# Attention stacks kept in SBUF in 32-row groups, row maxima added by matmul

**Profiler page.** The page is one execution under the profiler, slowest core; times in us unless marked ns, Lnnn a source line. Parts: engine busy times, 40 slices in busy tenths (PEclk is TensorE's granted clock), DMA queues, the critical chain, the costliest instruction groups (busy, mean ns, idle before and its releaser), DMA issues.

```text
span 509.7 us, 6887 instructions
## 1 busy us (share of the span) xinstructions
PE 393.5 (77%) x2304; PEld 281.8 (55%) x2304; DVE 319.7 (63%) x474; ACT 170.2 (33%) x302; POOL 147.3 (29%) x115
## 2 busy tenths in 40 slices
PE   0769979674724849476674849898989999999995
PEld 0524437231323636354453636556868888888885
DVE  6898999998715537283645546976764444444445
ACT  2300002552200536253443525644434234234231
POOL 6754797633330000020202020644313014022010
PEclk9998997877955779596968787999999999999999
DMA  7811200022545223342524263133003102012002
GB/s 244 283 31 32 51 12 0 0 71 96 122 116 176 58 69 70 80 86 60 100 59 94 62 145 78 24 95 90 24 1 109 38 34 89 21 38 71 0 0 82
DMA packets 24215, 37.10 MB, mean 73 GB/s; under 512 B 3816, under 2 KB 19312, under 8 KB 23040
## 3 DMA queue, kind: packets, MB, share of 16 engines
q1 hardware_dynamic: 22144, 35.22, 25.5%
q10 hardware_dynamic: 2048, 1.58, 1.0%
HBM read 28.05 MB, written 8.49 MB: 72 GB/s over the span
## 4 chain that ended last, share of the span: by engine, by line
PE 51%; DVE 19%; DMA 18%; SPq 6%; issue 2%; ACT 2%; POOL 1%; ACTq 1%; DVEq 0%; POOLq 0%
DMA QS<-mT 14%; PE PS L1161 6%; PE PS L1259 6%; PE PS L1260 6%; PE PS L1261 6%; PE PS L1175 5%; PE PS L1145 4%; SPq L232 3%; DMA C<-ctx_in 3%; DVE XN L683 3%; PE PS L1275 3%; PE PS L1277 3%; PE PS L1276 3%; PE PS L1065 2%; PE PS L1066 2%
## 5 line engine op out<-in xcount | busy, mean ns | idle before, releaser
L864 DVE TENSOR_REDUCE negm<-PS 128x4 f32<-128x1024 f32 x64 | 77.2, 1223 | 79.8 <-PE PS L1145 78.0
L432 ACT ACTIVATE KVP<-PS 128x512 f32<-128x512 f32 x128 | 73.1, 599 | 122.1 <-PE PS L1161 119.8
L1161 PE MATMUL PS<-QS,KS 128*128 128x256 f32 x256 | 63.4, 346 | 52.5 <-DMA QS<-mT 52.2
L1161 PEld LDWEIGHTS PS<-QS,KS 128*128 128x128 f32 x256 | 44.1, 218 | 66.3 <-issue 38.3
L630 POOL TENSOR_TENSOR KS<-C,QS 128x768 fp32r<-128x768 f32 x17 | 31.8, 1868 | 106.4 <-ACT QS L471 105.8
L1145 PE MATMUL PS<-KS,QS 128*128 128x256 f32 x256 | 48.6, 321 | 14.6 <-DMA KS<-ak_dram 10.2
L1259 PE MATMUL PS<-HI,QS 128*128 128x512 f32 x136 | 53.5, 393 | 0.0
L1260 PE MATMUL PS<-LO,QS 128*128 128x512 f32 x136 | 53.3, 392 | 0.0
L1261 PE MATMUL PS<-HI,KS 128*128 128x512 f32 x136 | 52.9, 389 | 0.0
L977 DVE TENSOR_TENSOR KVP<-KVP,PS 128x512 f32<-128x512 f32 x34 | 23.3, 685 | 45.4 <-PE PS L1261 45.4
L1145 PEld LDWEIGHTS PS<-KS,QS 128*128 128x128 f32 x256 | 42.1, 228 | 17.4 <-issue 10.6
(11 more groups left out here) (161 smaller groups left out, 657.1 us busy)
## 6 DMA issues: line engine op xcount, KB each, us to landing
C<-wpack_in SPq DMA_DIRECT2D x17, 448.0 KB, 3.2
QS<-q_dram SPq DMA_DIRECT2D x16, 256.0 KB
KS<-k_dram SPq DMA_DIRECT2D x32, 128.0 KB
T<-kpad_in SPq DMA_DIRECT2D x16, 128.0 KB, 3.0
o_dram<-osb SPq DMA_DIRECT2D x32, 64.0 KB, 2.1
T<-o_dram SPq DMA_DIRECT2D x8, 256.0 KB, 11.9
q_dram<-HI SPq DMA_DIRECT2D x2, 768.0 KB, 16.1
X<-x_in SPq DMA_DIRECT2D x2, 512.0 KB, 5.4
```

The source lines that it names most:

```text
L432: act.activation(EXPS[q][:, 512 * g:512 * g + 512], PS[:, 4 + g % 2, :], ACT.Exp).then_inc(S["p_done"], 1)
L864: dve.tensor_reduce(negm[:, j % 2, hb:hb + 4, half], banks(tile_bank(j, k), 2).rearrange("p (h s) -> p h s", h=4), AX.X, ALU.max, negate=T ...
L1161: last = mm(PS[:, 4 + g % 2, k * L:(k + 1) * L], KS[j][:, g, k * 128:(k + 1) * 128], QS[j][:, g, :], start=True, stop=True)
```

**Starting point.**

- time, median of 3 runs: 510.9 us (509.57 to 511.81)
- span of the profiled execution: 509.7 us, within the three times
- PE busy: 393.5 us (77%)
- DVE busy: 319.7 us (63%)
- ACT busy: 170.2 us (33%)
- POOL busy: 147.3 us (29%)
- moved by DMA: 37.10 MB in 24215 packets
- chain that ended last, by engine: PE 51%, DVE 19%, DMA 18%, SP queue 6%
- first and last score (L1161): 167.4 and 342.0 us
- granted PE clock, 170 to 180 us and 180 to 190 us: 0.95 and 0.73
- granted PE clock, 320 to 360 us: 1.00

**Task.**

```python
def _L1_xattn_ref(target, source, target_mask, source_mask, Wq, bq, Wk, bk, Wv, bv):
    ...
    q = jnp.einsum('oc,bct->bot', Wq, target) + bq[None, :, None]
    k = jnp.einsum('oc,bcs->bos', Wk, source) + bk[None, :, None]
    v = jnp.einsum('oc,bcs->bos', Wv, source) + bv[None, :, None]
    q = q.reshape(b, HEADS, HEAD_DIM, t)
    ...
    dot = jnp.einsum('bhdt,bhds->bhts', q, k) / math.sqrt(HEAD_DIM)
    mask = target_mask[:, :, :, None] * source_mask[:, :, None, :]
    dot = mask * dot - (1.0 - mask) * NEG
    amap = jax.nn.softmax(dot, axis=-1) * mask
    out = jnp.einsum('bhts,bhds->bhdt', amap, v)
    return out.reshape(b, HEADS * HEAD_DIM, t)

x = x + tanh(g_xattn[0]) * _L0_xattn_ref(_layernorm(x), ...)      # long convolution mixer
x = x + tanh(g_ffn[0]) * _L0_ffn_ref(_layernorm(x), ...)          # quantised layer
x = x + tanh(g_xattn[1]) * _L1_xattn_ref(_layernorm(x), ctx, mask, mask, ...)
x = x + tanh(g_ffn[1]) * _L1_ffn_ref(_layernorm(x), ...)          # routed experts
```

**Modification.** q and k no longer go through DRAM. Their weights are permuted so that four heads lie in the four 32-row groups of a stack, and 64 KB transfers from SBUF to SBUF fill all four stacks once (two batches in each). The matmuls of scores and maxima take 30 rows of one group. The split maxima are written by GpSimd into columns of NM; add_max adds them to q in PSUM by matmuls with the identity, and ScalarE copies the sum to Q2, which the scores read. weigh sums all 16 heads of a batch in one PSUM bank, numerators in its left half and denominators in its right, with v spread into 32-column blocks by GpSimd, so that one eviction (take_ov) brings them where GpSimd adds them to x. The loops over units are unrolled.

```diff
+        Q2 = sb("Q2", [128, 2, 2, L], f32r)
+        NM = sb("NM", [128, 2, 2, 2, 128], f32r)
...
@@ SyncE
-            with sp.Fori(1, NH0 // 4) as i:
-                load_T(i)
...
+            load_T(1)
             sp.wait_ge(S["aux_out"], 32)
+            sp.wait_ge(S["zeroed"], 4)
+            for j in range(4):
                 for dst, src in ((QS, aq_dram), (KS, ak_dram)):
+                    for g in range(4):
+                        rows = src[:, 2 * j:2 * j + 2, :].rearrange("r b t -> r (b t)").unsqueeze(1).to_broadcast([6, 4, 2 * L])
+                        sp.dma_start(dst[j][32 * g + 24:32 * g + 30, :, :, :].bitcast(f32), rows).then_inc(S["aux_in"], 16)
+                if j % 2:
+                    load_T(2 + j // 2)
+            def stack(dst, parts, src, j, done):
+                for r in parts:
+                    for g in range(4):
+                        rows = src[32 * g:32 * g + 32, 512 * j:512 * j + 512].bitcast(f32)
+                        sp.dma_start(dst[j][32 * g + 8 * r:32 * g + 8 * r + 8, :, :, :].bitcast(f32), rows).then_inc(done, 16)
+            for j in range(4):
+                sp.wait_ge(S["k_hi"], j + 1)
+                stack(KS, (0, 1), KHI, j, S["k_in"])
+                sp.wait_ge(S["k_lo"], j + 1)
+                stack(KS, (2,), KLO, j, S["k_in"])
+            for j in range(4):
+                sp.wait_ge(S["q_hi"], j + 1)
+                stack(QS, (0, 2), row(HI[:, :, :]), j, q_in[j])
+                sp.wait_ge(S["q_lo"], j + 1)
+                stack(QS, (1,), row(LO[:, :, :]), j, q_in[j])
...
@@ ScalarE
+            def take_q2(o):
+                act.wait_ge(S["aux_ps"], o + 1)
+                need(act, "e_ps", 8 * (o - 1))
+                act.activation(Q2[:, o % 2, :, :].rearrange("p a l -> p (a l)"), PS[:, 7, :], ACT.Copy).then_inc(S["q2_done"], 1)
+            def take_ov(b):
+                act.wait_ge(S["pv_done"], 4 * b + 4)
+                need(act, "x3_done", 3 * (b - 1) + 1 if b > 1 else 0)
+                act.activation(OV[b % 2], PS[:, 6, :], ACT.Copy).then_inc(S["ov_done"], 1)
...
@@ GpSimd
+            def negate_max(o):
+                pool.wait_ge(S["s_used"], 4 * o + 4)
+                need(pool, "aux_ps", o - 1)
+                src = negm[:, o % 2, :, :, :]
+                rows = NM[:, o % 2, :, :, :].rearrange("p a h (g r) -> p a g h r", r=32)
+                after(pool, pool.tensor_copy(rows[:, :, :, :, 28], src), "nm_done", 2 * o + 1)
+                pool.tensor_tensor(rows[:, :, :, :, 29], src, rows[:, :, :, :, 28].bitcast(f32), ALU.subtract).then_inc(S["nm_done"], 1)
...
@@ VectorE
+            def maximum(o, p):
+                dve.wait_ge(S["s_ps"], 4 * o + p + 1)
...
+                dve.tensor_reduce(negm[:, o % 2, p // 2, g:g + 2, :], banks(g, 2).rearrange("p (g h s) -> p g h s", g=2, h=2),
                                   AX.X, ALU.max, negate=True).then_inc(S["s_used"], 1)
...
@@ TensorE
+            def max_pair(o, p):
...
+                need(pe, "s_used", 4 * o + p - 1)
+                for half in range(2):
+                    for g in (2 * (p % 2), 2 * (p % 2) + 1):
+                        rows = slice(32 * g, 32 * g + RQ)
+                        last = mm(PS[:, g, half * L:(half + 1) * L], QS[j][rows, a, b2, half * 128:(half + 1) * 128],
+                                  KS[j][rows, a, b2, :], start=True, stop=True)
                 last.then_inc(S["s_ps"], 1)
+            def add_max(o):
...
+                mm(PS[:, 7, :], identr[:, :], QS[j][:, a0:a0 + 2, b2, :], start=True, stop=False, skip_group_check=True)
+                for a in range(2):
+                    for half in range(2):
+                        c = a * L + half * 128
+                        last = mm(PS[:, 7, c:c + 128], NM[:, o % 2, a, half, :], identr[:, :], start=False, stop=(a + half == 2), skip_group_check=True)
+                last.then_inc(S["aux_ps"], 1)
+            def score(o, i):
...
+                need(pe, "p_done", 8 * o + i - 1)
+                rows = slice(32 * g, 32 * g + RQ)
                 for k in range(2):
+                    last = mm(PS[:, 4 + i % 2, k * L:(k + 1) * L], KS[j][rows, a0 + a, b2, k * 128:(k + 1) * 128],
+                              Q2[rows, o % 2, a, :], start=True, stop=True)
                 last.then_inc(S["e_ps"], 1)
+            def weigh(o, a):
...
                 for k in range(2):
+                    for part in range(2):
+                        for g in range(4):
+                            w = VZ[b % 2][:, k, g, 32 * q:32 * q + 32] if part == 0 else sums[:, 32 * q:32 * q + 32]
+                            last = mm(PS[32 * g:32 * g + 32, 6, part * L:(part + 1) * L], w, PR[4 * a + g][:, k * L:(k + 1) * L],
+                                      start=(first and k == 0 and part == 0), stop=(q == 3 and k == 1), skip_group_check=True)
                 last.then_inc(S["pv_done"], 1)
+            def octet(o, between=None):
...
+                score(o, 0)
+                score(o, 1)
+                ahead(0)
+                score(o, 2)
+                if o > 0:
+                    weigh(o - 1, 1)
+                score(o, 3)
+                ahead(1)
+                score(o, 4)
+                score(o, 5)
...
+                if o + 1 < NO:
+                    add_max(o + 1)
+                ahead(2)
+                score(o, 6)
+                weigh(o, 0)
+                score(o, 7)
+                ahead(3)
```

More of the change, by code:

```diff
@@ L74, in flamingo_program @@
         LO = sb("LO", [128, B, L], f32r)
[L75 to L80, removed]
+        VA = sb("VA", [128, 2 * B, 128])
+        QS = [sb(f"QS{j}", [128, 4, 2, L], f32r) for j in range(4)]
+        KS = [sb(f"KS{j}", [128, 4, 2, L], f32r) for j in range(4)]
+        Q2 = sb("Q2", [128, 2, 2, L], f32r)
+        NM = sb("NM", [128, 2, 2, 2, 128], f32r)
+        negm = sb("negm", [128, 2, 2, 4, 2])
+        identr = sb("identr", [128, 128], f32r)
+        W3P = sb("W3P", [128, 2, 128])
+        sums = sb("sums", [128, 160])
         osb = sb("osb", [128, 2, 4, L])
@@ L112, in flamingo_program @@
         HH = [osb[:, 0, 2 * r:2 * r + 2, :].rearrange("p a l -> p (a l)") for r in range(2)]
[L113 to L118, removed]
+        WHI = [flat(QS[r][:, :, :, :])[:, 0:WCOLS] for r in range(4)]
+        WLO = [flat(KS[r][:, :, :, :])[:, 0:768] for r in range(4)]
+        HHI = [flat(QS[r][:, :, :, :])[:, 1024:1536] for r in range(2)]
+        HLO = [flat(KS[r][:, :, :, :])[:, 1024:1536] for r in range(2)]
+        CBT = [flat(QS[t][:, :, :, :])[:, 1536:2048] for t in range(2)]
+        ZR = flat(KS[0][:, :, :, :])[:, 1536:2048]
         R1, R2 = (QF[:, c:c + 256].rearrange("p (b i j) -> p b i j", b=B // 2, i=NE) for c in (1536, 1792))
@@ L231, in store_part @@
[L231 to L241, removed]
@@ L269, in move_max @@
[L269 to L280, removed]
@@ L282, in load_nd @@
[L282 to L291, removed]
+            sp.dma_start(aq_dram.rearrange("r b t -> b r t"), AQ.bitcast(f32)).then_inc(S["aux_out"], 16)
@@ L298, in load_w @@
                 sp.dma_start(WST[r], wpack[ds(c, 1), :, :].rearrange("c p n -> (c p) n")).then_inc(w_in[r], 16)
[L300 to L317, removed]
+            sp.wait_ge(S["vp_ps"], 4)
             load_w(0, 0, True)
             load_w(1, 1, True)
-            for j in range(4):
-                sp_unit(B // 2 - 1, j, False, True)
             for c in range(2, 4):
                 load_w(c, c % 2)
-            store_o(B - 1, 1)
-            load_nd(B - 1, 1)
             with sp.Fori(1, NCH // 4) as i:
@@ new lines, in take_ov @@
+            def take_ov(b):
+                act.wait_ge(S["pv_done"], 4 * b + 4)
+                need(act, "x3_done", 3 * (b - 1) + 1 if b > 1 else 0)
+                act.activation(OV[b % 2], PS[:, 6, :], ACT.Copy).then_inc(S["ov_done"], 1)
+            take_q2(0)
+            for o in range(NO):
+                for i in range(4):
+                    exp_head(o, i)
+                if o % 2 == 0 and o > 0:
+                    take_ov(o // 2 - 1)
+                exp_head(o, 4)
+                exp_head(o, 5)
+                if o + 1 < NO:
+                    take_q2(o + 1)
+                exp_head(o, 6)
+                exp_head(o, 7)
+                if o == NO - 1:
+                    act.wait_ge(S["l_done"], 2)
+                    act.activation(EX[:, 0:4, :], EX[:, 0:4, :], ACT.Exp).then_inc(S["l_exp"], 1)
+                    act.activation(CB[:, 0:4, NE:NE + 1], LG[:, 0:4, NE:NE + 1], ACT.Exp, scale=-1.0).then_inc(S["l_exp"], 1)
@@ L628, in split_low @@
+            negate_max(0)
+            negate_max(1)
+            pool.wait_ge(S["x3_done"], 1)
+            for o in range(NO - 4):
+                if o % 2 == 0 and o > 0:
+                    spread_v(o // 2 + 1)
+                negate_max(o + 2)
+                if o % 2 and o > 1:
+                    add_attention((o - 3) // 2)
             def split_low(c, r):
@@ new lines, in reciprocal_of @@
```

(150 more changed lines are left out.)

282 lines of the change are left out of this document (102 added, 180 removed).

**Effect.** Run time went down by 2.8%.

The changed kernel takes 498.7 us (median of 4 runs, 494.46 to 509.52) against 511.4 before (median of 4); the ratio is 0.9715 with a 95% interval of 0.9647 to 0.9783. One of the four runs (509.52) was in a slower state, so the ratio is that of the other three. It is faster, by about 14 us (2.8%), where 61 were forecast. The profiled execution took 494.46 us, its span is 492.6.

The account below looks back on a forecast made before the run. With the 72 us of stops for maxima gone, TensorE was to set the pace of the octets: first score at 150 + 16 x 8.3 + 168 for the tail = 451 us; predicted 450 us, range 427 to 474.

Parts of the forecast that it names:

- The wait of 72 us: Attention stretch: old kernel's stops for the row of maxima, about 72 us together, 14% of the span, taken as gone.
- The first score at 150 us: Start of attention: stacks filled near 140 us, first score at about 150, some 17 us earlier than before.
- the filling of the stacks: Before the scores: 48 k and 12 first-q-quarter transfers inside SBUF, about 0.5 us issue each, ending near 140 us.
- the 10 allowed: From stacks filled near 140 us, first maxima, their sum and the copy bring the first score to about 150.
- allowed 3 us: Before attention: 32 aux transfers stand between the loads of T; 3 us allowed against the earlier start.
- The 127.6 us: Old kernel's start: time given for the last q half being ready, with scores starting about 40 us later through DRAM.
- 16 octets of 8.3 us: Score stretch: TensorE work of 9.2 us per octet without overlap, taken as 8.3 since row groups may run side by side.
- The low clock as the rival: Attention: 32-row matmuls leave TensorE at 1.2 GHz throughout, 15.4 us per octet, about 564 us; chance of slower 0.06.
- Tail: After the last score: 168 us, perhaps a few us less with the o_dram round trip.

Follow-up runs that it names:

- weigh_pairs: Changed kernel with T loads first, plus weigh with 8 matmuls instead of 16 and 16 small transfers per batch to place results: 534.6 us, ratio 1.0426.
- full_rows_pairs: Changed kernel with T loads first, last k stack issued by ScalarE, 128-row maxima and score matmuls, and 8-matmul weigh: 493.6 us, ratio 0.9592.
- one_denominator: Changed kernel without denominators of all but each group's first head, so most weighs have 8 matmuls instead of 16: 482.2 us, ratio 0.9417.
- t_first_k_act: Changed kernel with all T loads before the 32 aux transfers and the last k stack issued by ScalarE: 481.9 us, ratio 0.9393.

**Why the prediction was wrong: the start, the octet and its clock.**

The forecast was 450 us; the measured time is 498.7, and the profiled span of 492.6 is 42 us over the forecast sum of 451, which was first score at 150 us, 16 octets (half batches) of 8.3 us, and 168 us after the last score. Two of the three terms failed: the first score came 16.7 us later, and the scores took 22.9 us more than 16 x 8.3. The third was 2.2 us off.

**Main cause of the measured outcome.** Dropping the stack reloads is worth 60 us: the old kernel, made to load its stacks once (later units then use the wrong batch), took 452.0 us (ratio 0.8821, 0.8769 to 0.8873). The changed kernel gives most of this back on TensorE: from first to last score it takes 155.7 us, where the old kernel without reloads takes 117.7. Of these 38 us some 31 are the octet, 8.70 us at the full clock against 6.77 for the old unit of 8 heads, 16 times; 6.6 are four octets that took 1.64 us more because the clock fell. It starts its scores no earlier than the old kernel did (166.7 us against 167.4), which is 2.3 us later than the old kernel without reloads, and from the last score to the end it takes 2.4 us more than that one. What is left is 17 us in the profiled runs, and 14 by the ratio.

**The wait of 72 us goes away: right, though it is worth 60.** The chain of the old kernel named the transfer of the maxima. Moved to a queue of its own its slowest landing fell from 10.7 to 7.5 us, and the kernel took 503.3 us, since the wait passed to the stack reloads; only without these did 60 us go. The forecast named the reloads as what delays the maxima, and the change removes both, so this step held.

**The first score at 150 us: wrong, by 16.7 us.** The step that failed is the filling of the stacks: 48 transfers of k and 12 of q at 0.5 us of issue each were to end near 140 us. They began at 110.7, near the 110 that the forecast implies, but took 43.7 us instead of 30: a k transfer took 0.73 us, so 48 of them took 35.3, and q, complete at 136.6, was issued only from 146.0. Left out altogether was that the data then still lags: q landed 4.25 us after its last issue began, and 4 to 18 in the other runs. From there to the first score it was 8.6 us, inside the 10 allowed. The 32 auxiliary transfers between the loads of T (which the mixer waits for) were allowed 3 us, which the sum does not contain, and cost more: with all T loads first the k transfers begin 5.5 us earlier, the first score comes 5.6 us earlier, and the kernel took 488.2 us. With ScalarE issuing a quarter of k as well it took 481.9 us. (The 127.6 us that the forecast calls the last q half is the start of the low part of q's first quarter; no term hangs on it.)

**16 octets of 8.3 us: the pace at the full clock nearly right, the rest left out.** That TensorE bounds the octet held: halving three of four weighs (the matmuls of the exponentials with v and with ones) took 2.58 us from two octets, exactly their shortening. 8.70 against 8.3 is 6 us over the first 14 octets. The stretch took 155.7 us instead of 133: besides those 6, the four drops to half clock in the trace cost 4 x 1.64 = 6.6 us, the last two octets took about 26 us instead of 16.6, since they also hold filler, the transposes of x and the router's logits (their lines stood in the old profile and were counted as plain octets), and the rest, about 2 us, is the beginning at half clock.

**The low clock as the rival: seen, at a smaller size.** The forecast gave 32-row matmuls leaving TensorE at half clock throughout a chance of 0.06 and a time of 564 us. The clock did fall, but in single stretches. Between the first octet and the last two, where TensorE did not wait for maxima, only runs with these matmuls show it: with all 128 rows the granted clock was 1.00 from 160 to 300 us and every octet between the first and the last two took 9.09 us. With 30 rows and every weigh halved it stood at 0.50 from 170 to 320 us, 10.83 us per octet and 534.6 us in all; with 128 rows and the same halved weigh it was 1.00 from 170 to 260 us and an octet took 7.34 us. They are not enough by themselves: with 30 rows and three of four weighs halved the clock was 1.00 from 190 to 290 us. So it is not shown that the doubled weigh, which costs 1.7 us per octet (2 x 0.86), is what kept the clock up most of the time.

**Tail: right.** From the last score to the end it is 170.2 us; 168 were forecast.

**What stays open.** Why q lands 4 us after its last issue in one run and 15 to 18 in another is not settled, nor why the drops of the clock come where they do, nor what besides the 30-row matmuls goes with them. Of the kernels that compute the whole reference the fastest is the one with the loads of T first and a quarter of k issued by ScalarE, 481.9 us, ratio 0.9393 (0.9348 to 0.9439).

**What to carry to other kernels.**

A wait in the chain names the transfer that landed last, not the one that filled the queue; give it a queue of its own in thought, and ask which wait stands behind it. When a change moves an engine from waiting to bound, price the engine's added work first, and read the last round of a loop apart from the others. Count issues: these 64 KB transfers cost the issuing engine 0.57 us (GpSimd) to 0.78 us (ScalarE) each (12 in 6.81 us and 12 in 9.38), and whatever is needed first must be issued first.

**What was unexpected of the hardware.**

TensorE was busy 96% of a stretch and still had a granted clock of 0.50, for 150 us on end, with matmuls of 30 rows (weigh_pairs, 170 to 320 us); the same columns with 128 rows ran at 1.00 for the first 90 us of the scores (full_rows_pairs, 170 to 260 us). With 30 rows, a little more work in the weighs and no small transfers it ran at 1.00 as well, for 100 us, busy 88% (one_denominator, 190 to 290 us). So the busy share of the profile did not tell the clock in these runs. Matmuls in different row groups did overlap: at the full clock two of them start 0.01 us apart, with 128 rows 0.12, and an octet was 8.70 us against 9.09. And 64 KB transfers from SBUF to SBUF held the DMA share at 0.53 with SyncE's queue alone (changed kernel, 120 to 140 us) or with ScalarE's beside it (t_first_k_act, 112 to 121 us).
